# Two exponentials of expert gates computed as powers of e on POOL instead of ScalarE's exponential

### Which function is being tuned?

```python
# L0: softmax over the two best logits only
logits = einsum('bsh,eh->bse', nf, gate_weight) + gate_bias
scores, idx = top_k(logits, 2)
w = softmax(scores, axis=-1)
...
# L3: softmax over all eight logits, then the two best
logits = xt @ gate_w.T
scores = softmax(logits, axis=1)
top_scores, sel = top_k(scores, 2)
...
x = x + L0_xattn(layernorm(x), ctx); x = x + L0_ffn(layernorm(x))
...
x = x + L3_xattn(layernorm(x), ctx); x = x + L3_ffn(layernorm(x))
```

### What does the change do?

Two of ACT's exponentials are gone: f0_exp(1), and f3_exp(1). POOL computes e to the power of the same values, base being a column that holds e, with its tensor_tensor and the operation pow. The first is placed ahead of all of POOL's work for the second attention, the second at the end of POOL's program. The two earlier exponentials, f0_exp(0) and f3_exp(0), stay on ACT.

```diff
+        base = sb("base", [P, 1])
...
             pool.wait_ge(*at("ld_later", 112))
+            pool.memset(base[:, :], math.e).then_inc(sem("base"), 1)
             c = Steps(pool, sem("maskd"))
             ...
+            ts = HALVES[1]
+            pool.wait_ge(*at("base", 1))
+            pool.wait_ge(*at("f0_gap", 2))
+            pool.tensor_tensor(gs[:, 3, ts], base[:, :].to_broadcast([P, T // 2]), gs[:, 2, ts], ALU.pow
+                               ).then_inc(sem("f0_gexp"), 1)
...
             pow_rstd("a3")
             pow_rstd("f3")
+            rest = lg[:, GATES[1], :].rearrange("p t e -> p (t e)")
+            pool.wait_ge(*at("f3_gap", 2))
+            pool.tensor_tensor(rest, base[:, :].to_broadcast([P, (T - J) * E]), rest, ALU.pow
+                               ).then_inc(sem("f3_gexp"), 1)
...
                     f0_unit(g, e)
                     if g == 0 and e < 2:
                         f0_tokens(2 + e)
-                    if g == 0 and e == 7:
-                        f0_exp(1)
...
                 if n == 5:
                     f3_tokens(3)
-                if n == 6:
-                    f3_exp(1)
```

### Where does the old version spend its time?

One profiled execution on the slowest core, in us unless ns is written; L12 is line 12 of the kernel. 1 busy time (PEld: TensorE's weight loads), 2 busy tenths in 40 slices (PEclk: granted clock), 3 DMA queues, 4 the chain that ended last, 5 costly groups with the idle time before them and its releaser, 6 DMA issues.

```text
span 665.7 us, 10638 instructions
## 1 busy us (share of the span) xinstructions
PE 560.8 (84%) x3342; PEld 371.5 (56%) x3349; DVE 418.8 (63%) x1148; ACT 277.5 (42%) x605; POOL 232.3 (35%) x232
## 2 busy tenths in 40 slices
PE   7999998878988798886999184589997368999997
PEld 5778887735655323333479153269997254444443
DVE  4869999878998527778212467314553677555553
ACT  6674445667565324430042213046664152322221
POOL 8324544410234501115515455736885201000000
PEclk9999999979899859997899656699999597999999
DMA  7575000292000000004311200120000200033330
GB/s 239 155 216 120 1 1 1 91 335 81 1 0 1 1 0 1 2 1 111 99 37 39 79 1 13 54 65 6 20 20 20 63 1 0 1 97 107 115 98 29
DMA packets 45120, 38.67 MB, mean 58 GB/s; under 512 B 4547, under 2 KB 35991, under 8 KB 45079
## 3 DMA queue, kind: packets, MB, share of 16 engines
q1 hardware_dynamic: 43031, 33.89, 17.4%
q0 software_dynamic: 2048, 4.26, 1.9%
HBM read 28.13 MB, written 10.01 MB: 57 GB/s over the span
## 4 chain that ended last, share of the span: by engine, by line
PE 68%; DVE 15%; ACT 5%; issue 4%; POOL 3%; DMA 3%; SPq 0%; DVEq 0%; ACTq 0%; POOLq 0%
PE bank L719 62%; POOL rows L625 2%; PE bank L860 2%; DVE st L1847 2%; DVE R L2156 2%; ACT R L1458 2%; ACT work L1599 1%; DVE xr L1864 1%; DVE mv L1854 1%; DMA work<-outs 1%; DMA R<-rows 1%; DVE work L2101 1%; DMA outs<-R 1%; DMA R<-in_L_xattn_Wq 1%; POOL xr L659 1%
## 5 line engine op out<-in xcount | busy, mean ns | idle before, releaser
L719 PE MATMUL bank<-work,R 103*32 103x512 f32 (+1 forms) x392 | 115.9, 623 | 1.8 <-issue 0.9
L719 PE MATMUL bank<-m2T,work 128*128 128x128 f32 x696 | 95.5, 283 | 6.9 <-DVE work L2101 3.2
L719 PEld LDWEIGHTS bank<-m2T,work 128*128 128x128 f32 x696 | 86.0, 195 | 15.7 <-issue 7.5
L719 PEld LDWEIGHTS bank<-work,R 103*32 103x32 f32 (+1 forms) x392 | 41.6, 153 | 60.2 <-issue 51.6
L586 POOL TENSOR_TENSOR rstd<-ve,nhalf 128x4 f32<-128x4 f32 x20 | 21.0, 1051 | 142.8 <-DVE ve L1857 142.7
L1842 DVE TENSOR_SCALAR m2T<-R 128x512 f32 (+1 forms) x47 | 27.2, 581 | 64.0 <-PE bank L719 63.9
L719 PE MATMUL bank<-work,m1T 128*128 (+1 forms) x376 | 56.2, 293 | 1.5 <-ACT work L1689 1.5
L719 PEld LDWEIGHTS bank<-R,work 128*128 128x128 f32 (+2 forms) x480 | 51.3, 180 | 10.5 <-issue 5.3
L719 PE MATMUL bank<-R,work 128*128 128x128 f32 (+2 forms) x480 | 53.1, 278 | 3.3 <-DVE X L1946 2.3
L1746 ACT ACTIVATE work<-bank,b1T 128x128 f32<-128x128 f32 x156 | 44.3, 368 | 26.0 <-PE bank L719 26.0
L561 POOL TENSOR_TENSOR work<-work,rs 128x1232 f32<-128x1232 f32 x15 | 33.7, 2248 | 57.7 <-DVE rs L1956 57.7
(11 more groups left out here) (366 smaller groups left out, 1010.1 us busy)
## 6 DMA issues: line engine op xcount, KB each, us to landing
R<-in_L_ffn_W SPq DMA_DIRECT2D x2, 2048.0 KB, 9.1
grpque<-gated SPq DMA_DIRECT2D x12, 256.0 KB, 3.5
work<-gated SPq DMA_DIRECT2D x12, 256.0 KB, 3.2
vwd<-R SPq DMA_DIRECT2D x4, 616.0 KB
R<-vwd SPq DMA_DIRECT2D x4, 576.0 KB, 5.1
R<-rows SPq DMA_DIRECT2D x8, 264.0 KB, 4.1
work<-outs SPq DMA_DIRECT2D x8, 256.0 KB, 3.7
R<-in_L_ffn_w SPq DMA_DIRECT2D x3, 512.0 KB, 6.4
```

Of the source, the lines that this page charges most:

```text
L719: return pe.matmul(o, l, r, start=start, stop=stop)
```

### How fast was the old version?

| | before |
|---|---|
| runs | 676.6, 666.52, 674.34 us, median 674.34 us |
| profiled execution | 667.48 us, span 665.7 us, mean granted clock 0.908 |
| PE busy | 560.8 us (84%) |
| DVE busy | 418.8 us (63%) |
| ACT busy | 277.5 us (42%) |
| POOL busy | 232.3 us (35%) |
| chain that ended last | PE 68%, DVE 15%, ACT 5%, issue 4%, POOL 3%, DMA 3% |

### What happened to the run time?

Run time went up by 2.4%.

The kernel with the change takes 687.31 us at the median (684.12 to 701.24, 10 runs) where the kernel before takes 673.12 us (666.52 to 677.02, 10 runs). The ratio is 1.0243, with a 95% interval from 1.0191 to 1.0294: 2.4% slower, some 16 us, and the interval begins just under 2%. In every ratio here executions more than 1.5% above the fastest of their kernel are left out, since they show a lower granted clock, while medians and ranges are of all of them. The profiled execution has a span of 686.2 us where before has 665.7 us.

The account below looks back on a forecast made before the run. PE was taken to set the pace, with DVE and so PE waiting for POOL's 96-column power. 674.3 - 0.7 + 18.5 = 692, lowered to 689 us because a smaller slope was as likely; 8 in 10 between 667 and 698.

Parts of the forecast that it names:

- The price: POOL's power: the 0.8 us above a plain pass belong to four columns, 0.2 us a column; 96 columns take about 20 us.
- The strongest rival: POOL's power: the 0.8 us are a fixed cost, columns cheap; time 673.5 us, no change; within 2% got 0.45.
- The wait: Last experts: DVE, asking for the exponentials at 582.20, stands still for about 19 us, and PE with it.
- The sum: Whole kernel: 674.3 - 0.7 + 18.5 = 692 us, with nothing later giving the wait back.
- The gain: First experts: PE loses about 0.8 us around ACT's two table loads and small exponential; 0.5 to 0.8 us come back.
- In the last experts nothing comes back for the two table loads: Last experts: ACT has idle time around its two loads, so removing them returns nothing.

### Why was the prediction right, and which of its terms were off?

The main cause: POOL's power costs by the column, 15.62 us for the 96 columns of the last experts, and DVE asks for the result about 1.1 us after it has made the input (581.09 and 582.20 us before the change). DVE waits 14.54 us and PE 14.77 us behind it, and TensorE then works at half clock (0.5 of full speed) for some microseconds. From the subtraction that makes the power's input to the end of the kernel it is 101.8 us, where before it was 84.87. With a plain product in place of the power, which leaves the exponential out, the same stretch takes 84.90 us and the kernel 1.0021 (0.9974 to 1.0069) of the time before; with this power alone, and the first exponential back on ACT, the kernel takes 1.0235 (1.0155 to 1.0315). The whole change measured 1.0243 (1.0191 to 1.0294), so within the intervals this power is all of the loss; in the traces it alone makes the stretch 16.74 us longer, and the whole change 16.93.

The prediction was 689 us, and 687.31 us was measured (673.12 before, where the forecast began at 674.3). Its terms came to 692; the 3 us that it took off stand on no row, so that the figure is this near is in part luck. Step by step:

- The price: all powers in the trace before are four columns wide and take 0.8 us more than a plain pass, and if that belongs to the columns, it is 0.2 us a column. The reading was right and the size too high. Measured at 8, 16, 32, 48 and 96 columns: 1.66, 2.90, 5.42, 8.00 and 15.62 us, which is (15.62 - 1.66) / 88 = 0.159 us a column and 0.39 us fixed. The forecast took too little as fixed, 0.25 us, the time of a plain pass, and divided the rest of one short instruction by its four columns. For 96 columns it said 20 us. The strongest rival, that the 0.8 us are fixed and columns cheap, is out by the same figures.
- The wait: DVE stands still for about 19 us, and PE with it. The chain was right: DVE waited 14.54 us and PE 14.77. Too long by the slope above.
- The sum: the wait less 0.7 us that come back, and nothing else. This step missed a term. TensorE's granted clock fell from 1.0 to 0.5 during the wait, and 2.1 to 2.3 us were lost behind it at 96 columns. With the power on 48 columns and a wait of PE of 7.37 us it was 2.5 us, so of these two waits the longer didn't cost more; shorter ones weren't tried. The slope too high and the clock left out nearly cancelled: 18.5 us in the sum, 16.9 in the trace.
- The gain: in the first experts 0.5 to 0.8 us come back with the two table loads. Half right. With that change and a plain product or ACT's exponential in the last experts, four units took 7.34 and 7.35 us in place of 8.18, 0.83 us back; with both exponentials on ACT and powers that nobody waits for it was 8.18 again. In the profile of the kernel with the whole change they took 8.40 us, and with the loads put back (only the 96-column power kept) also 8.40 us. There DVE, not ACT, held PE: a matmul waited 0.55 us for DVE's last pass, since DVE has its own passes for the second best logit just ahead. So the gain is there only in the executions where DVE isn't late, and it is too small to be seen in the whole time.
- In the last experts nothing comes back for the two table loads. Right: with the product in place of the power 84.90 us against 84.87.
- The profiles also differ by 3.6 us ahead of the last experts. This isn't the first power's: the profile with only the 96-column power has the same long first experts (58.46 us between the roundings of the first and the last group, 58.49 with both powers, 51.58 before) without it; with the first power and the plain product they are short (52.61 us); and powers that nobody waited for left the time at 0.9996 (0.9945 to 1.0048). What sets how long the clock stays low in that stage from one execution to the next wasn't tried.

The Trainium skill's page "ScalarE: Activation LUTs", What ACT_TABLE_LOAD costs, gives 1283 ns for the load, and the trace has 1.28 us. It adds a drain of 1380 ns to each switch, which by an estimate would be 5.3 us for the pair. The trace of the kernel before differs, and decides: ACT is taken for 161.11 - 158.30 = 2.81 us with both loads and the exponential, so 2.8 us of ACT's time are what the change could save there at most.

### What carries over to other kernels?

Before an operation is moved to another engine, ask for its price at the width that it will have: a small instance that looks cheap (1.05 us for four reciprocal deviations) was 15 times dearer at 96 columns, while ACT's exponential took 0.28 us for them and 2.8 us with both table loads, all of it in ACT's idle time. Then ask who waits for it and what stands behind that wait in its queue; the same power cost nothing where nobody waited. Add the clock to a new wait of PE: behind waits of 7.4 and 14.8 us it was 2.1 to 2.5 us here.

### What did the runs show of the hardware?

- The power on POOL takes 0.39 us and 0.159 us a column of 128 partitions, from 8 to 96 columns, with gates or a constant -1.5 as exponents (the same within 0.01 us at 8 and at 96 columns); a plain product of 96 columns takes 0.34 us. The Trainium skill's "GPSIMD Engine Reference", 3.1, gives about 2.6 cycles an element for a two-input pass; at the 1.2 GHz that the page uses an estimate for 0.159 us would be 190 cycles, some 70 times as much. The plain products here bear the page out roughly: 267 ns for 48 columns and 345 ns for 96, so 78 ns for 48 columns, where 2.6 cycles an element would be an estimated 104 ns.
- TensorE's clock fell to 1.2 GHz in waits of 7.4 and of 14.8 us, and the work lost behind them was the same within 0.4 us.
- Powers on POOL for 24 us beside DVE's passes of 128x512 left these at 680 and 685 ns (682 and 684 before).
